# Attention's front half: the order of two sigmoids on VectorE, and of an exponential and a logarithm on ScalarE

**Trace summary.** The page is one execution under the profiler, slowest core; times in us unless marked ns, Lnnn a source line. Parts: engine busy times, 40 slices in busy tenths (PEclk is TensorE's granted clock), DMA queues, the critical chain, the costliest instruction groups (busy, mean ns, idle before and its releaser), DMA issues. The chain is left out here.

```text
span 2283.7 us, 44056 instructions
## 1 busy us (share of the span) xinstructions
PE 2023.4 (89%) x16519; PEld 1347.0 (59%) x16519; DVE 1644.6 (72%) x3673; ACT 869.8 (38%) x1694; POOL 834.9 (37%) x871
## 2 busy tenths in 40 slices
PE   3898998998998898898899899989899997898885
PEld 2573563564564465456456357666899996344443
DVE  6968759848948848857876973442367766999986
ACT  2031333233234134134223223123266664886872
POOL 2523413622541551451362363130566653221211
PEclk7997999998899899889899999698999999899997
DMA  3000000000000000000000000212522223110000
GB/s 111 11 1 15 1 2 15 10 13 15 1 22 15 1 20 17 1 20 6 12 13 9 15 10 18 85 47 94 175 73 72 71 72 90 37 33 14 5 10 14
DMA packets 70178, 72.47 MB, mean 32 GB/s; under 512 B 12976, under 2 KB 58592, under 8 KB 69840
## 3 DMA queue, kind: packets, MB, share of 16 engines
q1 hardware_dynamic: 61296, 51.75, 7.6%
q0 software_dynamic: 8672, 17.91, 2.2%
HBM read 38.05 MB, written 27.43 MB: 29 GB/s over the span
## 5 line engine op out<-in xcount | busy, mean ns | idle before, releaser
L669 ACT ACTIVATE a_prep<-ps 128x1536 f32<-128x1536 f32 (+1 forms) x112 | 155.5, 1389 | 329.7 <-PE ps L1302 216.0
L897 DVE TENSOR_REDUCE a_mpart<-ps 128x4 f32<-128x512 f32 x320 | 199.2, 681 | 68.0 <-PE ps L1243 46.4
L1837 ACT ACTIVATE b_hid<-ps,b_stage 128x128 f32<-128x128 f32 x572 | 163.0, 368 | 139.2 <-PE ps L1952 139.2
L1822 POOL DMA_INDIRECT rows_y<-b_orow,b_target x143 | 163.5, 1144 | 120.0 <-DVE b_orow L1927 117.2
L482 POOL TENSOR_TENSOR a_X<-a_X,a_txy 128x480 f32<-128x480 f32 (+14 forms) x240 | 181.1, 771 | 68.4 <-DVE a_txy L847 67.0
L476 POOL TENSOR_TENSOR a_K<-a_K,a_yU 128x480 f32<-128x480 f32 (+14 forms) x120 | 83.5, 696 | 326.9 <-DVE a_yU L842 325.8
L1117 PE MATMUL ps<-a_txy,cst 128*128 128x480 f32 (+14 forms) x480 | 180.4, 482 | 12.0 <-DVE a_txy L829 11.3
L1952 PE MATMUL ps<-b_hTp,b_stage 128*128 128x128 f32 x1144 | 152.9, 277 | 0.0
L1961 PE MATMUL ps<-b_stage,b_hid 128*128 128x128 f32 x1144 | 151.3, 275 | 0.3 <-ACT b_hid L1837 0.3
L864 DVE TENSOR_TENSOR a_mats<-ps,cst 128x512 f32<-128x512 f32 x112 | 69.9, 683 | 106.0 <-PE ps L1146 106.0
L1557 POOL DMA_INDIRECT rows_h<-a_mats,r_slot x112 | 111.1, 992 | 83.9 <-DVE a_mpart L897 60.0
(11 more groups left out here) (467 smaller groups left out, 4498.8 us busy)
## 6 DMA issues: line engine op xcount, KB each, us to landing
b_hrow<-rows_h SPq DMA_DIRECT2D x143, 65.0 KB, 1.9
b_w<-in_wexp SPq DMA_DIRECT2D x16, 514.0 KB, 10.0
d_got<-rows_y SPq DMA_DIRECT2D x32, 256.0 KB, 3.9
rows_h<-a_txy SPq DMA_DIRECT2D x19, 325.0 KB
rows_y<-b_orow,b_target POOLq DMA_INDIRECT x143, 2.4
out<-xs SPq DMA_DIRECT2D x8, 256.0 KB, 2.3
cst<-in_const SPq DMA_DIRECT2D x1, 1865.5 KB, 14.8
rows_h<-a_mats,r_slot POOLq DMA_INDIRECT x112
```

Of the source, the lines that this page charges most:

```text
L669: nc.scalar.activation(Pt[:, at:at + width, :], ps[:, 4:4 + width, :], ACT.Exp).then_inc(e_exp.sem, width)
L897: nc.vector.tensor_reduce(mpart[:, i, j, 4 * g:4 * g + 4], ps[:, 4 + n % 4, :].rearrange("p (r j) -> p r j", r=4), AX.X, ALU.max).then_inc ...
L1822: nc.gpsimd.indirect_dma_start(yrows, bass.IndirectOffsetOnAxis(target[:, p % DEEP:p % DEEP + 1], 0), orow[:, p % DEEP, :], None).then_inc ...
L1837: last = nc.scalar.activation(hid[:, p % 2, f, :], ps[:, p % 2, 128 * f:128 * f + 128], ACT.Gelu, bias=stage[:, p % 3, AT_B1 + f:AT_B1 + f ...
```

**Old kernel.**

| what | before |
|---|---|
| median of 3 runs | 2269.69 us (2268.11 to 2274.26) |
| profiled execution, its time | 2285.53 us |
| its span | 2283.7 us |
| mean granted TensorE clock | 0.918 |
| PE (TensorE) busy | 2023.4 us (89%) |
| DVE (VectorE) busy | 1644.6 us (72%) |
| ACT (ScalarE) busy | 869.8 us (38%) |
| POOL (GpSimd) busy | 834.9 us (37%) |

**Reference program.**

```python
q = (x @ Wq).reshape(B, T, H, d); k = (x @ Wk).reshape(B, T, H, d); v = (x @ Wv).reshape(B, T, H, d)
w = x @ wA @ wB
wp = jnp.pad(w, ((0, 0), (2, 0), (0, 0)))
w = wp[:, 0:T] * conv_w[:, 0] + wp[:, 1:T + 1] * conv_w[:, 1] + wp[:, 2:T + 2] * conv_w[:, 2]
w = jax.nn.silu(w).reshape(B, T, H, d)
w = w * jax.lax.rsqrt(jnp.sum(jnp.square(w), -1, keepdims=True) + EPS_NORM)
beta = 2.0 * jax.nn.sigmoid(x @ beta_w)
g = jax.nn.log_sigmoid(x @ g_w + g_b)
q = _rmsnorm(q, qnorm_w)
k = _rmsnorm(k, knorm_w)
...
A = jax.scipy.linalg.solve_triangular(L, Rhs, lower=True, unit_diagonal=True)
...
P = jax.nn.softmax(logits, axis=-1)
o = jnp.einsum('bhij,bhjd->bhid', P, v)
```

**Modification.** VectorE: the two pieces of beta's sigmoid (addition, reciprocal) move behind gy, and the three of the weights' sigmoid (addition, reciprocal, product w0) move ahead of qf. ScalarE: the exponential that the weights' sigmoid needs changes places with the logarithm of q's sum of squares. The strings that weave the generators stay as they are, and so does the number of pieces. The order in which the two sigmoids use gate1 turns round, and the wait that guards it moves with it.

```diff
@@ ScalarE
                 nc.scalar.activation(ebeta, ps[:, 3, :], ACT.Exp, scale=-1.0).then_inc(e_ebeta.sem, 1)
                 yield
+                act.wait_ge(*e_conv())
+                nc.scalar.activation(esig, conv, ACT.Exp, scale=-1.0).then_inc(e_esig.sem, 1)
+                yield
                 act.wait_ge(*e_sum(0))
                 nc.scalar.activation(sq[0], ps[:, 3, :], ACT.Ln, bias=DH * 1e-5).then_inc(e_log.sem, 1)
-                yield
-                act.wait_ge(*e_conv())
-                nc.scalar.activation(esig, conv, ACT.Exp, scale=-1.0).then_inc(e_esig.sem, 1)
                 yield
@@ VectorE
-                ve.wait_ge(*e_ebeta())
-                nc.vector.tensor_scalar(gate1, ebeta, 1.0, None, ALU.add).then_inc(e_beta.sem, 1)
-                yield
-                ve.wait_ge(*e_beta(0))
-                nc.vector.reciprocal(ebeta, gate1).then_inc(e_beta.sem, 1)
+                ve.wait_ge(*e_esig())
+                ve.wait_ge(*e_conv())
+                nc.vector.tensor_scalar(gate1, esig, 1.0, None, ALU.add).then_inc(e_silu.sem, 1)
+                yield
+                ve.wait_ge(*e_silu(0))
+                nc.vector.reciprocal(esig, gate1).then_inc(e_silu.sem, 1)
+                yield
+                ve.wait_ge(*e_silu(1))
+                nc.vector.tensor_tensor(w0, conv, esig, ALU.mult).then_inc(e_silu.sem, 1)
                 yield
                 ve.wait_ge(*e_inv(0))
                 nc.vector.scalar_tensor_tensor(qf[:, :], ps[:, 1, :], wts["qn"][:, 0:1], inv[0],
                                                ALU.mult, ALU.mult).then_inc(e_q.sem, 1)
                 yield
-                ve.wait_ge(*e_esig())
-                ve.wait_ge(*e_conv())
-                ve.wait_ge(*e_beta())
-                nc.vector.tensor_scalar(gate1, esig, 1.0, None, ALU.add).then_inc(e_silu.sem, 1)
-                yield
-                ve.wait_ge(*e_silu(0))
-                nc.vector.reciprocal(esig, gate1).then_inc(e_silu.sem, 1)
-                yield
-                ve.wait_ge(*e_silu(1))
-                nc.vector.tensor_tensor(w0, conv, esig, ALU.mult).then_inc(e_silu.sem, 1)
-                yield
                 ve.wait_ge(*e_proj(6))
                 nc.vector.tensor_scalar(gy, ps[:, 0, :], wts["g_b"][:, 0:1], None, ALU.add).then_inc(e_gy.sem, 1)
+                yield
+                ve.wait_ge(*e_ebeta())
+                ve.wait_ge(*e_silu(1))
+                nc.vector.tensor_scalar(gate1, ebeta, 1.0, None, ALU.add).then_inc(e_beta.sem, 1)
+                yield
+                ve.wait_ge(*e_beta(0))
+                nc.vector.reciprocal(ebeta, gate1).then_inc(e_beta.sem, 1)
                 yield
```

More of the change, by code:

```diff
@@ L733, in front @@
                 yield
-                ve.wait_ge(*e_ebeta())
-                nc.vector.tensor_scalar(gate1, ebeta, 1.0, None, ALU.add).then_inc(e_beta.sem, 1)
-                yield
-                ve.wait_ge(*e_beta(0))
-                nc.vector.reciprocal(ebeta, gate1).then_inc(e_beta.sem, 1)
-                yield
-                ve.wait_ge(*e_inv(0))
-                nc.vector.scalar_tensor_tensor(qf[:, :], ps[:, 1, :], wts["qn"][:, 0:1], inv[0],
-                                               ALU.mult, ALU.mult).then_inc(e_q.sem, 1)
-                yield
                 ve.wait_ge(*e_esig())
                 ve.wait_ge(*e_conv())
-                ve.wait_ge(*e_beta())
                 nc.vector.tensor_scalar(gate1, esig, 1.0, None, ALU.add).then_inc(e_silu.sem, 1)
@@ L754, in front @@
                 yield
+                ve.wait_ge(*e_inv(0))
+                nc.vector.scalar_tensor_tensor(qf[:, :], ps[:, 1, :], wts["qn"][:, 0:1], inv[0],
+                                               ALU.mult, ALU.mult).then_inc(e_q.sem, 1)
+                yield
                 ve.wait_ge(*e_proj(6))
                 nc.vector.tensor_scalar(gy, ps[:, 0, :], wts["g_b"][:, 0:1], None, ALU.add).then_inc(e_gy.sem, 1)
+                yield
[5 more added lines that the diff above has]
+                nc.vector.reciprocal(ebeta, gate1).then_inc(e_beta.sem, 1)
                 yield
```

**Forecast.** Bound by in-order handovers between VectorE, ScalarE and TensorE: 1.35 + 2.5 + 0.5 - 2.1 + 0.3, about 2.5 us, seven times 17.5, less 1.7 in the first sample, net +16, less 2 for the clock: 2284 us, range 2273 to 2291.

**Effect.** The edit cost 1.2% of the run time.

| what | before | after |
|---|---|---|
| median | 2269.23 us (10 runs, 2264.17 to 2275.34) | 2301.15 us (8 runs, 2287.88 to 2306.13) |
| span of the profiled execution | 2283.7 us | 2310.0 us |
| mean granted TensorE clock | 0.918 | 0.916 |

The ratio of the means is 1.0122, 95% interval [1.0097, 1.0147]: slower by 1.2%, some 28 us (the medians lie 31.9 us apart).

What follows compares the result with a forecast made beforehand.

Steps and rivals of the forecast that it cites:

- the gain is real but small: VectorE's idle before wf goes, 2.1 us per sample, 17.0 us over eight, as the weights' sigmoid starts a reciprocal earlier.
- a wait of 1.23 us for the exponential: After the convolution, ScalarE's copy delays the exponential esig, so VectorE starts 1.35 us later per overlapped sample.
- The uncovered handover: L888 comes 1.6 us later; of TensorE's 3.2 us to L1199 only gy's 0.74 is covered: 2.5 idle per overlapped sample.
- The 2 us taken off for a clock that might recover: Over the whole kernel: TensorE's clock, below full speed later in each phase (0.91), may recover a little with more idle.
- The half microsecond ahead of the last rolled copy: After wf, the last L1199 ends later than wf, so VectorE waits about 0.5 us more per overlapped sample.
- The first sample's gain of 1.7 us: In the first sample, where VectorE works alone with nothing woven in, the change gains about 1.7 us.
- The rival of a faster kernel: Rolled copies have slack, only wf's wait counts: about 1.4 us saved per sample, near 2258 us; faster by over 0.3%: 0.07.

**Why the prediction had the direction right and the size too small.**

**The main cause.** The change made the kernel 1.22% slower because it moved work of the front half past copies whose places in VectorE's order are fixed by position. These are the rolled copies, VectorE's copies of TensorE's products for the sample before (L892). The reciprocal of 3.34 us that covered TensorE's way from the copy of the maxima (L888) to the next rolled copy (128x320) now stands behind that copy. VectorE waits up to 4.18 us there in each overlapped sample; its waits of rolled copies for TensorE's roll products (L1199) went from 45.5 to 72.6 us. With only VectorE's weaving strings changed, so that the copy of the maxima comes two front pieces earlier and the 128x320 copy one later, and with both sigmoids in the new order, the ratio was 1.0044 [1.0015, 1.0073] instead of 1.0122. With the 128x320 copy moved ahead of the reciprocal in the kernel before, and no sigmoid moved, it was 1.0102 [1.0050, 1.0153]. The part of each sample that the diff touches, from the first convolution product to bw, grew by 27.7, 5.2 and 28.7 us over the eight samples in these three kernels. In them and in the four others that were run, that growth lies inside the interval of the timed ratio.

**That the gain is real but small: right.** VectorE's wait of 2.1 us ahead of wf (the product that normalizes w), 17.0 us over eight samples, went away. In its place came a wait of 1.23 us for the exponential in each overlapped sample (1.35 forecast), 9.3 us over all eight, as ScalarE had a rolled copy ahead of it.

**The uncovered handover: right in kind, sized at 2.5 us, measured at 3.69 to 4.18 in six samples of seven.** This is the step that failed. The forecast took the 3.2 us from the copy of the maxima to the end of the roll products from the kernel before and kept it fixed, although it had that copy coming 1.6 us later (1.8 measured), and so TensorE idle for that much longer. TensorE's idle grew from 0.81 to 2.62 us. In six of seven samples the clock fell behind it (in the last sample granted 0.54 over 1274.7 to 1278.4 us), and TensorE's two groups of roll matmuls, L1192 and L1199, took longer, in the last sample 2.07 and 1.81 us instead of 1.16 and 1.06. In the seventh the clock held, the wait was 2.56 us and the stretch 19.80 us, 2.75 more than the 17.05 before, against 2.5 forecast. Seven times 2.75, less 0.7 gained in the first sample, is 18.6 us; the six clock falls add the other 9.1 of the 27.7. Sixteen added matmuls in TensorE's idle brought L1199 back to 1.06 us in all seven samples, but held the groups behind them up by 0.8 us, and that kernel's ratio, 1.0089 [1.0062, 1.0116], is not clear of the change's. So what the fallen clock costs rests on the samples of the traces and not on a timing of its own. On the clock, the Trainium skill ("TensorE: Matmul & The Clock Gate", section "What's actually happening") tells of two levels, 1.2 GHz when idle and 2.4 GHz when busy. By that rule the trace agrees in six samples: near 0.5 behind the idle, 1.00 a few us later. In the seventh the same idle left the clock at 1.00.

**The 2 us taken off for a clock that might recover: wrong in sign where it counted.** Inside the stretch the clock cost 9.1 us more. Outside it the attention took 3.1 us less, which is within what traces differ by there, so no recovery is shown. The forecast of some 14 us in all fell short of the 27.7 by some 14: 9.1 by the clock falls, 2 by this term, 1.0 in the first sample and 0.25 in each of the seven others.

**The half microsecond ahead of the last rolled copy: right as time, hidden under another name.** VectorE did not idle there, since wf itself took 1.29 us instead of 0.69. K0, VectorE's product that normalizes K, now starts 1.4 us ahead of wf and not 3.6, so GpSimd's product of q and K0 (1.31 us) runs beside wf instead of ending in the wait ahead of it. With GpSimd held back until wf was done, wf took 0.68 us and VectorE idled 0.65 us ahead of that copy: the stretch was the same 19.80 us. The Trainium skill ("SBUF — State Buffer", section "SBUF: two separate sides") says that a VectorE instruction with two SBUF inputs and a GpSimd instruction that reads SBUF lock each other out of a shared pair of ports. The trace agrees: wf ended 0.55 us after GpSimd's product.

**The first sample's gain of 1.7 us: measured at 0.70.** Here nothing is woven in and wf's slowness does lie on the path: 1.75 us beside GpSimd. With GpSimd held back the first stretch took 14.14 us, 1.76 less than the 15.90 before, so the forecast left out just this collision.

**The rival of a faster kernel: ruled out.** It had the rolled copies with slack. They have none here: the stretch that they run through grew by 2.75 to 4.38 us in each overlapped sample, and the kernel got slower. A milder form, that moving the 128x320 copy two pieces later alone would cure it, fell too. That kernel stayed at 1.0084 [1.0057, 1.0112], as TensorE still idled 2.62 us and its sum of squares for w stood behind the late rolls.

**What stays open.** The change with VectorE's strings woven anew is still slower than before by 0.15% to 0.73%. Its trace shows 5.2 us of longer stretches, 0.23%. Whether more is lost elsewhere its timing can't say. Nor is it shown why the clock held in the second sample. It held there, and fell in the six others, also with the 128x320 copy two pieces later and with GpSimd held back.

**What to carry to other kernels.**

Where streams are woven by position, an exchange inside one stream moves every piece of it past fixed pieces of the other: before costing it, list which long instruction covers which handover, and see what stands there afterwards. A time taken from the old trace for another engine's answer is safe only while that engine's idle ahead of it stays the same: here TensorE, waiting 2.62 us instead of 0.81, answered at about half its clock in six samples of seven. One wait can hide a second: here curing the consumer's wait alone brought back 9.5 of 27.7 us, and curing the producer's late start as well brought back 22.5.

**What the runs showed of the hardware that was not expected.**

An idle of 2.62 us on TensorE was followed by a granted clock of 0.54 and by matmul groups of 2.07 and 1.81 us instead of 1.16 and 1.06 (last sample) in six of the seven overlapped samples, yet by a clock of 1.00 in one with the same idle. With the 128x320 copy moved in the kernel before, an idle of 3.00 us was followed by the lower clock in four samples and by 1.00 in three. TensorE's idle of at most 1.40 us in the change woven anew left L1199 at 1.06 us. VectorE's product of two 128x512 tiles took 0.69 us alone, 1.29 beside a GpSimd product that had begun 0.57 us earlier, and 1.75 beside one that had begun 0.10 us earlier: each time it ended about 0.55 us behind the other.
